# A Fourier tower with token blocks on one core: T's rows leave in two halves by two queues, V's first chunk and its stores swap queues, and row transforms become three fp32r products

### What is the reference?

```python
def _spectral_conv(x, w):                       # M1 = M2 = 20
    x_ft = jnp.fft.rfft2(x, norm='ortho')
    out = jnp.einsum('bixy,ioxy->boxy', x_ft[:, :, :M1, :M2], w.astype(x_ft.dtype))
    out_ft = jnp.zeros((B, w.shape[1], H, W // 2 + 1), dtype=x_ft.dtype)
    out_ft = out_ft.at[:, :, :M1, :M2].set(out)
    return jnp.fft.irfft2(out_ft, s=(H, W), norm='ortho')
x = coords @ fc0_w + fc0_b
x = jnp.transpose(x, (0, 3, 1, 2))
for sw, cw, cb in (...):                        # four layers
    x1 = _spectral_conv(x, sw)
    x2 = jnp.einsum('bchw,oc->bohw', x, cw) + cb[None, :, None, None]
    x = _gelu(x1 + x2)
x = _gelu(jnp.transpose(x, (0, 2, 3, 1)) @ fc1_w + fc1_b)
return (x @ fc2_w + fc2_b)[..., 0]
```

### Which lines change?

- A unit's rows of U are reordered so that the low half of ky is in partitions 0 to 39 and the high half in 40 to 79. The low half goes to T by SyncE's queue, the high half by GpSimd's. Spec stage 0 waits for the low halves alone, spec stage 5 for the high ones.
- The last unit's rows are written into UT's slot 0 and not into U.
- VS into UT (first chunk) is issued by SyncE, VS into vd by GpSimd. The last two of a layer wait for both evictions of the last "cols", of which VectorE now does the second.
- A split and a convolution stand ahead of the last "cols" in the order.
- Row transforms are three fp32r products of high and low halves. ScalarE writes the high half of XT, VectorE then subtracts it from the bank to get the low half. XT_high lies at XT's address, XT_low at that of S, GT and VS, so VectorE waits once in each layer until VS has gone out.

```diff
@@ -47,13 +47,18 @@
                 yield layer, "mix", i - 1, 0
+            if i == PAIRS + 1:
+                if layer == 0:
+                    yield layer, "split", 0, 0
+                    yield layer, "conv", 0, 0
+                else:
+                    yield layer, "split", 0, 1
+                    yield layer, "conv", 0, 1
             if i >= 2:
...
         if layer == 0:
-            yield layer, "split", 0, 0
-            yield layer, "conv", 0, 0
-        yield layer, "split", 0, 1
-        yield layer, "conv", 0, 1
+            yield layer, "split", 0, 1
+            yield layer, "conv", 0, 1
         for n in range(UNITS * GROUPS):
...
@@ -175,7 +185,12 @@
     X = sb("X", [128, GROUPS, 32, 2 * WIDTH])
+    with ExitStack() as under:
+        XT_high = under.enter_context(nc.sbuf_tensor("XT_high", [128, 2, 4, 512], F32R))
     XT = sb("XT", [128, 2, 4, 512])
+    XT_halves = (XT_high, XT_low)
+    rows_r = room.enter_context(nc.sbuf_tensor("rows_r", [128, 2, 80], F32R))
+    rows_u = sb("rows_u", [128, 80])
     XS = room.enter_context(nc.sbuf_tensor("XS", [128, 2, 2, 512], F32R))
@@ -206,17 +221,24 @@
     first_out = [sem(f"first_out{k}") for k in range(V_SLOTS)]
-    u_out = [sem(f"u_out{r}") for r in range(4)]
-    pool_begun = sem("pool_begun")
+    t_low = [sem(f"t_low{r}") for r in range(4)]
+    t_high = [sem(f"t_high{r}") for r in range(4)]
+    pool_begun, sp_begun = sem("pool_begun"), sem("sp_begun")
     zeroed = sem("zeroed")
     y_stored, y_free = sem("y_stored"), sem("y_free")
-    const_loads = [(rows_c[:, :], d["rows"]), (spec_c[:, :, :, :], d["spec"].rearrange("p (a b n) -> p a b n", a=2, b=2)),
+    const_loads = [(rows_c[:, :], d["rows"]), (rows_u[:, :], d["rows_u"]), (spec_c[:, :, :, :], d["spec"].rearrange("p (a b n) -> p a b n", a=2, b=2)),
                    (spec_t[:, :], d["spec_t"]), (cols_t[:, :], d["cols_t"]), (pix_t[:, :], d["pix_t"]),
...
                    (fc2_w[:, :, :], d["fc2_w"]), (fc2_b[:, :], d["fc2_b"])]
+    def row_slot(v, r):
+        return UT[:, 0, r, :] if v == UNITS - 1 else U[0:80, r, :]
     vd = nc.dram_tensor("vd", (MODES, UNITS, 16, 512), F32, kind="Internal").ap()
@@ -250,21 +272,32 @@
             for layer in range(LAYERS):
-                for i in range(PAIRS):
-                    for ky in range(2 * i, 2 * i + 2):
-                        sp.wait_ge(h_emptied, q * H_USES + 2 + H_AT[(layer, "cols", i, 0)] + ky % 2 + 1)
-                        sp.dma_start(vd[ky].rearrange("u x n -> (u x) n"), VS[:, ky % V_SLOTS, :]).then_inc(vs_out[ky % V_SLOTS], 16)
+                if layer > 0:
+                    for r in range(4):
+                        sp.wait_ge(t_high[r], (q * FORWARD + layer) * (16 * UNITS))
+                    sp.sem_inc(sp_begun, 1)
+                for ky in range(MODES):
+                    both = 2 if ky >= MODES - 2 else ky % 2 + 1
+                    sp.wait_ge(h_emptied, q * H_USES + 2 + H_AT[(layer, "cols", ky // 2, 0)] + both)
+                    sp.dma_start(UT[4 * ky:4 * ky + 4, 0, :, :], VS[0:16, ky % V_SLOTS, :]).then_inc(first_out[ky % V_SLOTS], 16)
                 for slot in range(V_SLOTS):
...
                     load_weights(layer + 1)
-                for u in range(2, UNITS):
-                    sp.wait_ge(z_filled, q * Z_USES + Z_AT[(layer, "z", u - 2, 3)] + 1)
-                    sp.dma_start(UT[:, u % 2, :, :], vd[:, u]).then_inc(v_in[u % 2], 16)
+                for u in range(2, UNITS + 2):
+                    if u < UNITS:
+                        sp.wait_ge(z_filled, q * Z_USES + Z_AT[(layer, "z", u - 2, 3)] + 1)
+                        sp.dma_start(UT[:, u % 2, :, :], vd[:, u]).then_inc(v_in[u % 2], 16)
+                    if layer < LAYERS - 1:
+                        v = u - 2
+                        for r in range(4):
+                            sp.wait_ge(rows_emptied, q * ROWS_USES + 2 + ROWS_AT[(layer, "rows", v, r)] + 1)
+                            sp.dma_start(T[16 * v + r:16 * v + 16:4, 0:KXM, :], row_slot(v, r)[0:40]).then_inc(t_low[r], 16)
     @block.gpsimd
@@ -280,16 +313,17 @@
                 for ky in range(MODES):
-                    pool.wait_ge(h_emptied, q * H_USES + 2 + H_AT[(layer, "cols", ky // 2, 0)] + ky % 2 + 1)
+                    both = 2 if ky >= MODES - 2 else ky % 2 + 1
+                    pool.wait_ge(h_emptied, q * H_USES + 2 + H_AT[(layer, "cols", ky // 2, 0)] + both)
                     pool.sem_inc(pool_begun, 1)
-                    pool.dma_start(UT[4 * ky:4 * ky + 4, 0, :, :], VS[0:16, ky % V_SLOTS, :]).then_inc(first_out[ky % V_SLOTS], 16)
+                    pool.dma_start(vd[ky].rearrange("u x n -> (u x) n"), VS[:, ky % V_SLOTS, :]).then_inc(vs_out[ky % V_SLOTS], 16)
                 if layer == LAYERS - 1:
...
                         pool.sem_inc(pool_begun, 1)
-                        pool.dma_start(T[16 * v + r:16 * v + 16:4, :, :], U[0:80, r, :]).then_inc(u_out[r], 16)
+                        pool.dma_start(T[16 * v + r:16 * v + 16:4, KXM:MODES, :], row_slot(v, r)[40:80]).then_inc(t_high[r], 16)
             for slot in range(V_SLOTS):
@@ -316,7 +350,7 @@
         pe.wait_ge(conv0_made, 2)
-        pe.wait_ge(split_weights, 2)
+        pe.wait_ge(split_weights, 4)
         with pe.Fori(0, QUARTERS) as q:
@@ -364,10 +398,10 @@
                 elif kind == "spec":
-                    if a == 0:
+                    if 2 * a in (0, KXM):
                         for r in range(4):
-                            pe.wait_ge(u_out[r], (q * FORWARD + layer) * (16 * UNITS))
+                            pe.wait_ge((t_high if a else t_low)[r], (q * FORWARD + layer) * (16 * UNITS))
                     bank = claim()
@@ -425,8 +459,10 @@
                     pe.wait_ge(rows_emptied, q * ROWS_USES + ROWS_AT[stage] + 1)
-                    pe.matmul(r_banks[ROWS_AT[stage] % 2][0:80, :], rows_c[:, 0:80], XT[:, a % 2, b, :], start=True, stop=True) \
-                      .then_inc(rows_filled, 1)
+                    for k, (data, table) in enumerate(PRODUCTS):
+                        mm = pe.matmul(r_banks[ROWS_AT[stage] % 2][0:80, :], rows_r[:, table, :], XT_halves[data][:, a % 2, b, :],
+                                       start=(k == 0), stop=(k == 2))
+                    mm.then_inc(rows_filled, 1)
                 elif kind == "fc1":
@@ -453,7 +489,8 @@
                 if kind == "cols":
-                    for kyh in range(2):
+                    for kyh in range(1 if a == PAIRS - 1 else 2):
                         act.wait_ge(h_filled, q * H_USES + H_AT[stage] + kyh + 1)
@@ -468,9 +505,14 @@
                     act.wait_ge(rows_filled, q * ROWS_USES + ROWS_AT[stage] + 1)
-                    if a >= 1:
-                        act.wait_ge(u_out[b], (q * FORWARD + layer) * (16 * UNITS) + 16 * a)
-                    act.activation(U[0:80, b, :], r_banks[ROWS_AT[stage] % 2][0:80, :], ACT.Copy).then_inc(rows_emptied, 1)
+                    if 1 <= a < UNITS - 1:
+                        for left in (t_low[b], t_high[b]):
+                            act.wait_ge(left, (q * FORWARD + layer) * (16 * UNITS) + 16 * a)
+                    act.activation(row_slot(a, b), r_banks[ROWS_AT[stage] % 2][0:80, :], ACT.Copy).then_inc(rows_emptied, 1)
+                elif kind == "pix":
+                    act.wait_ge(p_filled, q * P_USES + P_AT[stage] + 1)
+                    act.activation(XT_high[:, a % 2, :, 128 * b:128 * b + 128],
+                                   p_banks[P_AT[stage] % 2][:, :].rearrange("p (r n) -> p r n", r=4), ACT.Copy).then_inc(pix_high, 1)
                 elif kind == "fc1":
@@ -487,6 +529,9 @@
         dve.tensor_tensor(conv_r[:, 1, :], conv_w, conv_r[:, 0, :], ALU.subtract).then_inc(split_weights, 1)
+        dve.tensor_copy(rows_r[:, 0, :], rows_u[:, :]).then_inc(split_weights, 1)
+        dve.wait_ge(split_weights, 3)
+        dve.tensor_tensor(rows_r[:, 1, :], rows_u[:, :], rows_r[:, 0, :], ALU.subtract).then_inc(split_weights, 1)
         dve.wait_ge(conv0_filled, 1)
@@ -515,6 +560,12 @@
                     continue
+                if kind == "cols" and a == PAIRS - 1:
+                    slot = (MODES - 1) % V_SLOTS
+                    dve.wait_ge(h_filled, q * H_USES + H_AT[stage] + 2)
+                    for left in (vs_out[slot], first_out[slot]):
+                        dve.wait_ge(left, (q * LAYERS + layer) * (16 * MODES // V_SLOTS) + 16 * ((MODES - 1) // V_SLOTS))
+                    dve.tensor_copy(VS[:, slot, :], h_banks[1][:, :]).then_inc(h_emptied, 1)
                 if stage not in P_AT:
@@ -532,7 +583,14 @@
                 elif kind == "pix":
-                    copy = dve.tensor_copy(XT[:, a % 2, :, 128 * b:128 * b + 128], bank[:, :].rearrange("p (r n) -> p r n", r=4))
+                    if a == 0 and b == 0:
+                        for slot in range(V_SLOTS):
+                            for left in (vs_out[slot], first_out[slot]):
```

(11 more changed lines are left out.)

### What does the profiler show before the change?

The page is one execution under the profiler, slowest core; times in us unless marked ns, Lnnn a source line. Parts: engine busy times, 40 slices in busy tenths (PEclk is TensorE's granted clock), DMA queues, the critical chain, the costliest instruction groups (busy, mean ns, idle before and its releaser), DMA issues.

```text
span 3090.7 us, 69457 instructions
## 1 busy us (share of the span) xinstructions
PE 2640.0 (85%) x26194; PEld 1743.7 (56%) x26194; DVE 1480.9 (48%) x2755; ACT 1076.3 (35%) x1758; POOL 575.0 (19%) x875
## 2 busy tenths in 40 slices
PE   6989898979898989798989897989898966775776
PEld 4747474547474745474747454747464545544553
DVE  3535353335353543353535333535353365667576
ACT  1424243524242435242424352424243531312131
POOL 1122223111222231112222311122223100000000
PEclk8989898989998989798989898989898988888888
DMA  6544543345444433454454335554543300000000
GB/s 151 117 130 104 132 103 108 76 115 109 130 105 132 104 106 77 110 113 128 106 133 103 108 76 120 106 134 100 134 104 104 89 1 8 1 1 7 1 1 7
DMA packets 177090, 277.79 MB, mean 90 GB/s; under 512 B 84496, under 2 KB 106528, under 8 KB 167024
## 3 DMA queue, kind: packets, MB, share of 16 engines
q1 hardware_dynamic: 89328, 197.16, 25.2%
q0 software_dynamic: 87424, 75.99, 10.7%
HBM read 113.23 MB, written 85.98 MB: 64 GB/s over the span
## 4 chain that ended last, share of the span: by engine, by line
PE 71%; DVE 9%; DMA 9%; issue 7%; ACT 3%; POOL 0%; SPq 0%; POOLq 0%; DVEq 0%; ACTq 0%
PE z_bank L416 15%; PE z_bank L405 12%; PE r_bank L428 8%; DMA T<-U 7%; PE h_bank L396 6%; PE p_bank L374 5%; PE h_bank L437 5%; PE r_bank L386 4%; PE p_bank L423 4%; PE d_bank L777 2%; DMA UT<-VS 2%; PE p_bank L444 2%; ACT X L466 1%; PE a_bank L835 1%; DVE stage L1143 1%
## 5 line engine op out<-in xcount | busy, mean ns | idle before, releaser
L416 PEld LDWEIGHTS z_bank<-pix_t,UT 80*128 80x128 f32 x4096 | 566.4, 201 | 116.6 <-issue 71.2
L416 PE MATMUL z_bank<-pix_t,UT 80*128 80x128 f32 x4096 | 572.9, 285 | 61.7 <-DMA UT<-VS 61.7
L466 ACT ACTIVATE X<-z_bank,conv_b 128x512 f32<-128x512 f32 x512 | 351.6, 687 | 728.0 <-PE z_bank L416 728.0
L535 DVE COPY XT<-p_bank 128x512 f32<-128x512 f32 x384 | 264.3, 691 | 552.6 <-PE p_bank L423 552.6
L292 POOL DMA_DIRECT2D T<-U x384 | 245.5, 639 | 1012.1 <-ACT U L473 967.2
L405 PE MATMUL z_bank<-XS,conv_r 128*128 128x512 f32 x1152 | 386.8, 446 | 16.9 <-ACT X L466 16.8
L428 PE MATMUL r_bank<-XT,rows_c 128*80 128x512 f32 x768 | 389.5, 595 | 2.0 <-DVE XT L535 2.0
L463 ACT ACTIVATE VS<-h_bank 128x512 f32<-128x512 f32 x320 | 175.6, 595 | 562.5 <-PE h_bank L396 556.1
L512 DVE TENSOR_TENSOR XS<-X,XS 128x512 fp32r<-128x512 f32 (+1 forms) x512 | 352.7, 689 | 17.5
L510 DVE CAST XS<-X 128x512 fp32r<-128x512 f32 (+1 forms) x512 | 229.4, 448 | 154.1 <-PE z_bank L405 153.6
L423 PEld LDWEIGHTS p_bank<-ident,X 128*128 128x128 f32 x1536 | 194.8, 144 | 184.7 <-issue 184.7
(11 more groups left out here) (172 smaller groups left out, 2312.9 us busy)
## 6 DMA issues: line engine op xcount, KB each, us to landing
vd<-VS SPq DMA_DIRECT2D x320, 256.0 KB, 2.8
UT<-vd SPq DMA_DIRECT2D x112, 640.0 KB
T<-U POOLq DMA_DIRECT2D x384, 160.0 KB, 4.8
W<-in_spec_w SPq DMA_DIRECT2D x128, 200.0 KB, 10.3
UT<-VS POOLq DMA_DIRECT2D x320, 32.0 KB, 3.2
XP<-in_x_pix SPq DMA_DIRECT2D x4, 1024.0 KB, 10.4
X<-in_x_planes SPq DMA_DIRECT2D x16, 256.0 KB, 9.6
tok<-Y POOLq DMA_DIRECT2D x128, 8.0 KB, 1.9
```

The source lines that it names most:

```text
L416: mm = pe.matmul(zb[:, 128 * r:128 * r + 128], UT[:, a % 2, r, 128 * b:128 * b + 128], pix_t[:, :], start=False, stop=(r == 3))
L466: act.activation(X[:, b, 4 * a:4 * a + 4, :], z_banks[Z_AT[stage] % 2][:, :].rearrange("p (r w) -> p r w", r=4), ACT.Gelu, bias=conv_b[:, ...
L535: copy = dve.tensor_copy(XT[:, a % 2, :, 128 * b:128 * b + 128], bank[:, :].rearrange("p (r n) -> p r n", r=4))
```

### How long did it take before?

| | before |
|---|---|
| median of 3 executions (us) | 3090.81 |
| their range (us) | 3090.49 to 3106.5 |
| profiled execution: time, span (us) | 3092.51, 3090.7 |
| mean granted TensorE clock | 0.91 |
| TensorE, weight loads busy | 2640.0 us (85%), 1743.7 us (56%) |
| VectorE, ScalarE, GpSimd busy | 1480.9 us (48%), 1076.3 us (35%), 575.0 us (19%) |
| chain that ended last | PE 71%, DVE 9%, DMA 9%, issue 7%, ACT 3% |
| of it, DMA T<-U / DMA UT<-VS | 7% / 2% |
| GELU (L466), U eviction (L473), XT copy (L535), mean | 687, 593, 691 ns |
| split: cast (L510), subtract (L512), mean | 448, 689 ns |
| issue to landing, median: T<-U (160 KB), UT<-VS (32 KB), both GpSimd's queue | 4.8, 3.2 us |
| issue to landing, median: vd<-VS (256 KB), SyncE's queue | 2.8 us |

### What was expected?

TensorE was taken to bound the kernel inside a layer, transfers between layers. From 3091 us, -54 (T), -24 (V), -15 (clock), -5 (steady step) and +8 (tail) gave 3001 us; predicted 3000 us, range 2940 to 3060.

### Did it help?

Run time stayed within half a per cent, down by 0.33%.

Over 20 executions each, the changed kernel took 3089.03 us in the median (lowest 3071.72), the kernel before 3097.59 us (3090.32 to 3106.5). The ratio is 0.9967, 95% interval 0.9953 to 0.9981: about 10 us less, where 90 were forecast. A change of 0.33% lies inside the band of 0.5% that the forecast kept apart from "faster". (One execution of the changed kernel, 4052.47 us at a granted clock of 0.588, was disturbed; it is left out of the ratio, and without it the median is 3086.85 us.)

A forecast was written before the change was run, and what follows sets the result against it.

The forecast's parts named there:

- faster: Outcome for the whole kernel: 3000 us predicted, 2940 to 3060, given a chance of 0.87.
- within 0.5%: Outcome for the whole kernel: time within 0.5% of the kernel before, given a chance of 0.06.
- T's boundary: Between layers: only SyncE's low half is waited for, free UT slots save waits for U; 4.5 us, 12 times: -54.
- V's boundary: At V's first chunk: chunk through SyncE, last eviction shared with VectorE, convolution pulled ahead; 1.5 us, 16 times: -24.
- The clock: After the gaps between layers: shorter gaps let the granted clock return sooner, an estimate of -15 us.
- The steady step: Second phase: three fp32r products shorten TensorE's hold, but the ScalarE and VectorE chain limits it; 384 times 0 to 0.04 us, -5.
- The tail: After a layer's last z: ScalarE's added copy costs 0.7 us, 12 times: +8 us.

### Why was the prediction right in its direction only?

The change was forecast to save 90 us (3000 us, range 2940 to 3060) and saved about 10 (3089 us, ratio 0.9967). The sign was right, and the interval (0.9953 to 0.9981) is clear of 1; but a saving of 0.33% belongs to the outcome "within 0.5%", to which the forecast had given a chance of 0.06. The size and the range were wrong. The main cause: **the boundary where T leaves did not get shorter, because the low half of each row store, which TensorE waits for, is in flight together with the high half and is slowed by it.** With the high halves of the last unit held back until the low ones had landed, and nothing else altered, the twelve waits fell from 77.7 to 44.7 us and the kernel took 3056 us instead of 3089 (ratio 0.9869 to the kernel before). The second cause: pulling a convolution ahead of the last cols, with the last eviction shared between ScalarE and VectorE, cost 14 us; with the old order and eviction back the kernel took 3075 us (ratio 0.9906). The row products alone made the old kernel 1.2% faster (3066 us, ratio 0.9877); the other parts together gave 23 us of that away. Taken from the ratios, these three differences are 30, 19 and 28 us.

Step by step:

- **T's boundary (TensorE's wait for the last row stores of a layer), forecast -54 us, 4.5 us each.** This step failed. It took the landing time of a 256 KB store by SyncE's queue, 2.8 us, for that of a low half, and put the high half beside it at nothing. The 256 KB store spreads over 128 rows and leaves 16 completion records; a low half goes to four partitions and leaves four records of data, which we read as four DMA engines with ten packets of 2 KB on each. By itself that costs little: 3.4 us from issue to landing. Beside the high halves it took 6.4 to 6.9 us. The waits fell by 1.0 us each, 11.6 us in all, and most of this is luck: three of the twelve waits were short (4.4 to 4.9 us) where GpSimd was 2 us late with its high halves. With V's two queues swapped back no wait was short, and the twelve took 85.2 us, only 4 us less than before. The Trainium skill bears on the cause in "DMA: Bandwidth & Descriptors", section "Issuing engines are not separate DMA queues": transfers of SyncE and GpSimd run on the same 16 engines and interleave. What was measured agrees: 3.4 us alone, up to 6.9 us beside the high halves. Once the half stands alone, a wait is 3.7 us shorter than before, not far from the 4.5 us forecast.
- **V's boundary (TensorE's wait for V's first chunk), forecast -24 us.** Wrong in sign: the 16 waits grew by 5.8 us, and in layers 1 to 3 from 4.0 to 5.1 us each. Of its three parts, the queue was worth nothing that shows in the time (with V's queues swapped back 3092 us, ratio 0.9973 against 0.9967); the median 32 KB store landed 3.2 us after its issue by either queue. The convolution pulled ahead was taken for a gain, but it had been cover: it ran while the chunk was on its way, and it made cols, and so the chunk, later, behind a 0.56 us wait for VectorE's split. The shared eviction had the last slot ready 0.92 us after cols instead of 0.96 us. Undoing order and eviction gave back 14 us. What each of the two cost was not separated.
- **The clock, forecast -15 us.** It hung on shorter gaps, and there were hardly any. That a shorter gap brings the clock back sooner isn't shown either. Where the gaps were cut to 3.7 us by holding the high halves back, the mean granted clock in the 4 us behind the first 3 was 0.95, against 0.84 in the changed kernel; but the old kernel with the products alone had 0.92 behind gaps of 7.6 us. No gain in time came with it: from the end of the wait to the first cols it is 6.9 us in the changed kernel and 7.0 us with the short gaps. So no run shows this term.
- **The steady step (a step of the second phase), forecast -5 us.** Too small by a factor of six. TensorE's hold was well sized (0.78 us for 0.87, where 0.75 was forecast). The chain over ScalarE and VectorE was overestimated: the added copy takes 0.58 us and not the 0.69 of the GELU, and VectorE starts its next cast 0.08 us before the subtract ends. It leaves 0.14 us of slack. So a step follows TensorE, and with the products alone the twelve phases lost 30.9 us. In the whole change 14.5 us of them are left; waits for UT<-vd (5.8 us) are part of the rest, the other part was not traced to a single wait.
- **The tail (between the last z of a layer and the wait for T), forecast +8 us.** The wait for the low half of XT came (0.99 us a boundary), but the shorter products took it back: 7.5 us before and after.

Not forecast: the first phases grew by 13 us as soon as the products were in (590.1 to 603.6 us with the products alone). TensorE's pauses before its mixing that have no visible releaser grew by 10.5 us of this; they are the first line here before, the second with the products alone:

```profile
PE r_bank L386 <- issue: 14.7, 21, 2.0
```

```profile
PE r_bank L405 <- issue: 25.2, 26, 2.9
```

The trace's DMA packets point to their cause. Every one of these pauses, in all eight kernels, ended 1.1 to 1.8 us after a 16 KB packet of the queue that the profile calls "q8 instruction" had ended, a condition that holds for only 6% of the tower's time. We read them as TensorE waiting for its own instructions; why they grow with the products is open. With the high halves held back they take 24.7 us, against 19.1 us in the changed kernel, and its first phases are longer by about as much (609.5 against 604.8 us).

Not explained: the token part, whose code is the same, took 607 us instead of 614 in every kernel with the products, one profiled execution each, at a somewhat higher granted clock:

```profile
2500.00:2700.00 200.00, 139.66 (x949) 104.90 (x950) 130.11 (x313) 50.73 (x91) 0.00 (x0) 0.82 0.01 3
```

```profile
2495.00:2695.00 200.00, 138.84 (x984) 104.80 (x984) 132.41 (x316) 50.74 (x91) 0.00 (x0) 0.85 0.02 3
```

(before, then after; the granted clock is the third number from the end).

### What carries over to other kernels?

Splitting a transfer over two queues brings the urgent half no sooner as long as the other half is in flight beside it: hold the half that isn't urgent back until the urgent one has landed; here that was worth some 30 us, where the split itself was worth nothing that could be measured. Take a queue's landing time only from a transfer of the same shape, and look at how many completion records it leaves. And before work is moved ahead of a transfer's producer, ask whether it covers that transfer where it stands.

### What did the runs show of the hardware?

- A row store to four partitions by SyncE's queue left 1 + 4 completion records, one by GpSimd's 16; from issue to landing the last low half (80 KB) of a layer took 3.4 us with the high halves held back and mostly 6.7 to 6.9 us beside them.
- At three of the twelve boundaries (and at one more that stayed long) GpSimd issued its high halves some 2 us later than at the others; the three had T waits of 4.4 to 4.9 us instead of 7.1 us. All four are the boundary between layers 1 and 2, once in each quarter, and with the high halves held back GpSimd was 1.7 us late at the same four places. What held GpSimd back is open.
- The granted clock in the 4 us behind the first 3 after a T wait varied from 0.62 to 1.00 within one kernel with waits of about 7 us; at one boundary it was 0.62 after 7.2 us and 0.98 after 3.7 us, but the means over twelve (0.84, and 0.95 with short gaps) are not told apart from the 0.92 of another kernel with gaps of 7.6 us.
- Each of TensorE's pauses before the mixing without a visible releaser ended 1.1 to 1.8 us after a 16 KB packet of the instruction queue had ended (22 pauses, 19.1 us, in the changed kernel).
- ScalarE's copy from a bank to fp32r took 586 ns (mean of 384), its GELU of the same size 688 ns.
